# Graph attention with each node of a tile on its own partition, a shorter index selection, and a tail of whole tiles

**Profiler page.** The page is one execution under the profiler, slowest core; times in us unless marked ns, Lnnn a source line. Parts: engine busy times, 40 slices in busy tenths (PEclk is TensorE's granted clock), DMA queues, the critical chain, the costliest instruction groups (busy, mean ns, idle before and its releaser), DMA issues.

```text
span 5896.3 us, 39197 instructions
## 1 busy us (share of the span) xinstructions
PE 2851.2 (48%) x10076; PEld 1822.7 (31%) x10076; DVE 2924.5 (50%) x6428; ACT 1467.7 (25%) x1490; POOL 3310.0 (56%) x3204
## 2 busy tenths in 40 slices
PE   1221254445555545545454544544445554445569
PEld 0111133323333323323233323333323333333346
DVE  4443554445544545445464444554445544546455
ACT  3111122222212222222221222222222222222124
POOL 5676745665456565555645556555665556564530
PEclk6555566666666666666666666666666666666689
DMA  6444433444334443334533445433444334443330
GB/s 253 144 152 125 158 118 131 144 160 137 128 127 140 152 162 122 122 128 149 167 122 122 136 140 167 144 108 127 145 159 155 123 120 134 142 158 115 128 103 26
DMA packets 228380, 809.25 MB, mean 137 GB/s; under 512 B 59461, under 2 KB 60362, under 8 KB 207818
## 3 DMA queue, kind: packets, MB, share of 16 engines
q0 software_dynamic: 153600, 419.64, 23.6%
q1 hardware_dynamic: 56298, 321.92, 15.0%
q10 hardware_dynamic: 18432, 67.12, 2.8%
HBM read 690.99 MB, written 119.54 MB: 137 GB/s over the span
## 4 chain that ended last, share of the span: by engine, by line
another core or an unknown queue 29%; DVE 25%; PE 19%; issue 18%; ACT 4%; POOL 2%; DVEq 2%; DMA 1%; ACTq 0%; SPq 0%; POOLq 0%
DVE near L821 9%; PE acc L1293 7%; DVE top L750 4%; DVE key L756 3%; DVE wgt L909 3%; PE bank L1234 3%; POOL near L459 2%; PE bank L1215 2%; DVE lin L843 1%; PE bank L1250 1%; ACT nm_t L506 1%; DVEq L859 1%; PE pen L1282 1%; PE pen L1279 1%
## 5 line engine op out<-in xcount | busy, mean ns | idle before, releaser
L459 POOL DMA_INDIRECT near<-table_dram,idx x3200 | 3309.8, 1034 | 2370.3 <-DVE agg L824 1342.7
L1293 PE MATMUL acc<-hid,wgt 128*128 (+1 forms) x4096 | 1233.7, 453 | 411.2 <-issue 383.5
L909 DVE SCALAR_TENSOR_TENSOR wgt<-pen,a_slope,lin 128x512 f32<-128x512 f32 x512 | 365.1, 746 | 1953.0 <-remote 1802.0
L1293 PEld LDWEIGHTS acc<-hid,wgt 128*128 128x128 f32 x4096 | 918.5, 230 | 625.6 <-issue 468.7
L821 DVE TENSOR_TENSOR near<-near 128x3072 f32<-128x3072 f32 (+3 forms) x512 | 865.9, 1691 | 127.8 <-issue 53.6
L539 ACT ACTIVATE lin<-a_b,a_rise 128x512 f32<-128x512 f32 x468 | 320.2, 718 | 1968.8 <-DVE wgt L909 1682.7
L1279 PE MATMUL pen<-m_r,ones_b 3*128 3x512 bf16 x468 | 231.4, 494 | 991.1 <-DVE wgt L909 746.6
L1234 PE MATMUL bank<-w_sb,h_t 128*128 128x256 f32 x1024 | 460.9, 628 | 410.0 <-issue 276.7
L506 ACT ACTIVATE nm_t<-adj_i,big_c 128x2048 bf16<-128x2048 int32 x128 | 497.0, 3933 | 4.3 <-DMA adj_i<-in_adj_dram 4.3
L1234 PEld LDWEIGHTS bank<-w_sb,h_t 128*128 128x128 f32 x1024 | 314.5, 322 | 514.4 <-issue 425.6
L750 DVE MAX8 top<-key 128x8 f32<-128x256 f32 x1024 | 383.2, 414 | 55.1 <-remote 32.6
(11 more groups left out here) (143 smaller groups left out, 2271.6 us busy)
## 6 DMA issues: line engine op xcount, KB each, us to landing
adj_i<-in_adj_dram SPq DMA_DIRECT2D x128, 1024.0 KB
nmask_dram<-nm_t ACTq DMA_DIRECT2D x128, 512.0 KB
nm_q<-nmask_dram SPq DMA_DIRECT2D x29, 2048.0 KB
near<-table_dram,idx POOLq DMA_INDIRECT x3200
h_q<-table_dram SPq DMA_DIRECT2D x32, 512.0 KB
x_q<-in_x_dram SPq DMA_DIRECT2D x32, 512.0 KB
xmid_dram<-x_q SPq DMA_DIRECT2D x32, 512.0 KB
o_q<-xmid_dram SPq DMA_DIRECT2D x32, 512.0 KB
```

Source lines behind the costliest of these rows:

```text
L459: pool.indirect_dma_start(out=near[:, t % 2, k, :], out_offset=None, in_=table, in_offset=bass.IndirectOffsetOnAxis(ap=idx[:, t, k:k + 1], ...
L909: nc.vector.scalar_tensor_tensor(wgt[:, c % 2, i * QR:(i + 1) * QR], pen[:, i, :], a2_slope[:, j:j + 1], lin[:, i, :], ALU.add, ALU.add).t ...
L1293: mm = nc.tensor.matmul(acc[:, t, 0:C + 1], wgt[:, c % 2, i * QR + t * P:i * QR + (t + 1) * P], hid[:, bass.ds(batch * NJ + j, 1), 0:C + 1 ...
```

**Old kernel.**

| what | value |
| --- | --- |
| median of 3 executions | 5925.04 us (5919.44 to 5930.97) |
| the profiled execution: its own time | 5898.12 us |
| the profiled execution: its span in the trace | 5896.3 us |
| TensorE busy | 2851.2 us (48%) |
| VectorE busy | 2924.5 us (50%) |
| ScalarE busy | 1467.7 us (25%) |
| GpSimd busy | 3310.0 us (56%) |
| software-driven DMA queue (the gather) | 419.64 MB, 23.6% of 16 engines |
| hardware-driven queues q1 and q10 | 321.92 and 67.12 MB, 15.0% and 2.8% |

**Computes.**

```python
def _layernorm(x, axis=-1, eps=1e-5):
    m = jnp.mean(x, axis=axis, keepdims=True)
    v = jnp.var(x, axis=axis, keepdims=True)
    return (x - m) / jnp.sqrt(v + eps)

def _L0_gnn_ref(A, X, W, b):
    ...
    scores = jnp.where(mask, pri, neg_inf)
    vals, idx = jax.lax.top_k(scores, S)
    valid = vals > neg_inf
    feats = jax.vmap(lambda x, i: x[i])(X, idx)
    feats = jnp.where(valid[..., None], feats, neg_inf)
    agg = feats.max(axis=2)
    degree = mask.sum(axis=-1)
    agg = jnp.where((degree <= S)[..., None], jnp.maximum(agg, 0.0), agg)
    h = jnp.concatenate([X, agg], axis=-1)
    return jax.nn.relu(jnp.einsum('bnf,fo->bno', h, W) + b)

def _L1_gnn_ref(x, mask, W, a, bias):
    ...
    hidden = jnp.einsum('bni,oi->bno', x, W)
    av = jnp.einsum('bno,ko->bnk', hidden, a)
    attn = av[..., 0][:, :, None] + av[..., 1][:, None, :]
    attn = jax.nn.leaky_relu(attn, negative_slope=0.2)
    attn = jnp.where(mask > 0, attn, attn - 1e12)
    attn = jax.nn.softmax(attn, axis=-1)
    return jnp.einsum('bnm,bmo->bno', attn, hidden) + bias

h = jnp.maximum(_layernorm(x), 0.0)
x = x + _L0_gnn_ref(adj, h, L0_gnn_W, L0_gnn_b)
h = jnp.maximum(_layernorm(x), 0.0)
x = x + _L1_gnn_ref(h, adj, L1_gnn_W, L1_gnn_a, L1_gnn_bias)
```

**Change tried.** Three things are changed together.

1. Attention of a quad is done tile by tile, with the 128 nodes of a tile on the partitions and all 2048 neighbours on the free axis. TensorE forms the neighbour scores plus the non-edge penalty in two halves of 1024 columns (`scores`), ScalarE makes the leaky part (`rises`), DVE subtracts and takes the row maximum in one pass (`arguments`), ScalarE takes the exponential of 2048 columns with the row sum (`exponents`), TensorE transposes the weights in blocks of 128 (`turn_chunk`), ScalarE copies them out of PSUM (`copy_turned`), and TensorE multiplies (`product_chunk`). DVE ends each tile with a reciprocal and one fused multiply-add (`attended`). The bias of layer 1 is added in the projection. The masks are loaded back tile by tile.
2. The selection of indices works on float words with an offset, so that a few conversion and mask operations fall away, and its second rounds look at 200 columns in place of 256.
3. The tail works through whole tiles (`UNITS`), two quads of it split by columns into a part that is known early and a part that is known late.

```diff
--- before.py
+++ after.py
...
+UNITS = [(LAST - 4, t, WHOLE) for t in range(T)]
+UNITS += [(LAST - 3, t, FIRST) for t in range(T)] + [(LAST - 2, 0, FIRST)]
+EARLY = len(UNITS)
+UNITS += [(LAST - 3, t, SECOND) for t in range(T)] + [(LAST - 2, 0, SECOND)]
+UNITS += [(LAST - 2, t, WHOLE) for t in range(1, T)]
+UNITS += [(a, t, WHOLE) for a in (LAST - 1, LAST) for t in range(T)]
...
+            def copy_turned(k, slot):
+                act.wait_ge(turned, k + 1)
+                act.wait_ge(wgt_used, k + 1)
+                nc.scalar.activation(wgt[:, slot, :], turn[:, :], ACT.Copy).then_inc(wgt_made, 1)
+            def rises(a, t):
+                for h in range(2):
+                    act.wait_ge(y_made, 2 * (T * a + t) + h + 1)
+                    nc.scalar.activation(args[:, t % 2, h * HALF:(h + 1) * HALF], score(h), ACT.Relu,
+                                         bias=a1_c[:, t:t + 1], scale=-RISE / SLOPE).then_inc(rise_made, 1)
+            def exponents(a, t):
+                act.wait_ge(max_made, T * a + t + 1)
+                nc.scalar.activation(args[:, t % 2, :], args[:, t % 2, :], ACT.Exp, bias=nmax[:, t:t + 1],
+                                     accum_out=den[:, t:t + 1]).then_inc(exp_made, 1)
...
-                nc.vector.tensor_scalar(top_i[:, :], top[:, :, :].rearrange("p u k -> p (u k)"), 0.0, None, ALU.max
-                                        ).then_inc(ix_step, 1)
-                dve.wait_ge(ix_step, ix_n.next())
-                words_i = top_i[:, :].unsqueeze(2).to_broadcast([P, 2 * TOP, GB])
-                powers = pow_i[:, :].unsqueeze(1).to_broadcast([P, 2 * TOP, GB])
-                nc.vector.tensor_tensor(bits[:, :].rearrange("p (k j) -> p k j", j=GB), words_i, powers,
+                words = TOP + SW
+                picked = top[:, :, :].rearrange("p u k -> p (u k)")[:, 0:words].unsqueeze(2)
+                picked_i = picked.bitcast(I32).to_broadcast([P, words, GB])
+                picked = picked.to_broadcast([P, words, GB])
+                powers = pow_i[:, :].unsqueeze(1).to_broadcast([P, words, GB])
+                place = cst[:, C_J:C_J + GB].unsqueeze(1).to_broadcast([P, words, GB])
+                flat = lambda x: x.rearrange("p u g -> p (u g)")[:, 0:words * GB]
+                by_word = lambda x: x.rearrange("p (k j) -> p k j", j=GB)
+                nc.vector.tensor_tensor(by_word(bits[:, 0:words * GB]), picked_i, powers,
                                         ALU.bitwise_and).then_inc(ix_step, 1)
                 ix_n.next()
-                nc.vector.tensor_scalar(high_i[:, :], top_i[:, :], (2 ** GB - 1) ^ 0xFFFFF, None, ALU.bitwise_and
-                                        ).then_inc(ix_step, 1)
+                nc.vector.scalar_tensor_tensor(by_word(flat(key2[:, :, :])), picked, GB / WORD, place,
+                                               ALU.mult, ALU.subtract).then_inc(ix_step, 1)
                 dve.wait_ge(ix_step, ix_n.next())
-                high = high_i[:, :].unsqueeze(2).to_broadcast([P, 2 * TOP, GB])
-                place = cst[:, C_J:C_J + GB].unsqueeze(1).to_broadcast([P, 2 * TOP, GB])
-                nc.vector.scalar_tensor_tensor(
-                    key2[:, :, :].rearrange("p u (k j) -> p (u k) j", j=GB), high, GB / 2.0 ** GB, place,
-                    ALU.mult, ALU.subtract).then_inc(ix_step, 1)
-                dve.wait_ge(ix_step, ix_n.next())
-                nc.vector.scalar_tensor_tensor(
-                    key[:, :, :].rearrange("p u g -> p (u g)"), bits[:, :], 0.0,
-                    key2[:, :, :].rearrange("p u g -> p (u g)"), ALU.is_gt, ALU.mult).then_inc(ix_step, 1)
+                nc.vector.scalar_tensor_tensor(flat(key[:, :, :]), bits[:, 0:words * GB], 0.0, flat(key2[:, :, :]),
+                                               ALU.is_gt, ALU.mult).then_inc(ix_step, 1)
                 between()
                 dve.wait_ge(ix_step, ix_n.next())
-                top_rounds(key, ix_n, second)
+                top_rounds(key[:, :, 0:SW * GB], ix_n, second)
             def index_write(pair, ix_n):
-                nc.vector.tensor_scalar(miss[:, :, :], top[:, :, :], 0.0, code[:, 1:2], ALU.is_equal, ALU.mult
-                                        ).then_inc(ix_step, 1)
-                dve.wait_ge(ix_step, ix_n.next())
-                nc.vector.scalar_tensor_tensor(idx[:, 2 * pair:2 * pair + 2, :], miss[:, :, :], code[:, 0:1],
-                                               top[:, :, :], ALU.add, ALU.subtract).then_inc(idx_ready, 1)
+                nc.vector.tensor_scalar(idx[:, 2 * pair:2 * pair + 2, :], top[:, :, :], -1.0, code[:, 0:1],
+                                        ALU.mult, ALU.add).then_inc(idx_ready, 1)
                 dve.sem_clear(ix_step)
...
+            def argument(slot, made, side, c0, c1, to):
+                dve.wait_ge(rise_made, made)
                 dve.nop(nofuse=True)
+                out = args[:, slot, c0:c1]
+                nc.vector.tensor_tensor_reduce(out=out, in0=out, in1=score(side)[:, 0:c1 - c0], scale=1.0,
+                                               scalar=-3.0e38, op0=ALU.subtract, op1=ALU.max, accum_out=to
+                                               ).then_inc(y_free, 1)
+            def arguments(a, t):
+                n = T * a + t
+                for h in range(2):
+                    argument(t % 2, 2 * n + h + 1, h, h * HALF, (h + 1) * HALF, pmax[:, t, h:h + 1])
+                dve.wait_ge(y_free, 2 * n + 4)
+                nc.vector.tensor_scalar(nmax[:, t:t + 1], pmax[:, t, 0:1], pmax[:, t, 1:2], -1.0, ALU.max, ALU.mult
+                                        ).then_inc(max_made, 1)
+            def attended(a, t):
+                n = T * a + t
+                dve.wait_ge(wgt_used, NC * (n + 1) + 2)
+                if t == 0:
+                    dve.wait_ge(x1_in, 16 * (a + 1))
+                nc.vector.reciprocal(rden[:, t:t + 1], den[:, t:t + 1]).then_inc(out_step, 1)
+                dve.wait_ge(out_step, n + 1)
+                nc.vector.scalar_tensor_tensor(o_q[:, t, :], acc[:, 0:C], rden[:, t:t + 1], o_q[:, t, :],
+                                               ALU.mult, ALU.add).then_inc(acc_read, 1)
...
                 gathered(0)
-                if "attend" in stages:
-                    attend_setup(a, lo)
+                argued(0)
                 finished(0)
                 gathered(1)
-                if "index" in stages:
-                    index_words(s + 1, 0)
-                attended(0)
-                def after_first():
-                    finished(1)
-                    attended(2)
-                if "index" in stages:
-                    index_write(0, woven(after_first, 1, 3))
-                    index_words(s + 1, 1)
-                else:
-                    attended(1)
-                    after_first()
-                    attended(3)
+                ix_n = Count(2)
+                index_words(s + 1, 0)
+                ended(0)
+                index_rounds(ix_n, lambda: finished(1), lambda r: argued(1) if r == 0 else None)
+                index_write(0, ix_n)
+                index_words(s + 1, 1)
                 gathered(2)
-                attended(4)
-                finished(2)
-                rest = "index" in stages and lo < LAST - 1
-                if rest:
-                    ix_n = woven(lambda: attended(6), 5, 7)
-                else:
-                    attended(5, 6, 7)
+                ended(1)
+                argued(2)
+                ix_n = Count(2)
+                index_rounds(ix_n, lambda: finished(2), lambda r: None,
+                             lambda r: (ended(2), argued(3)) if r == 1 else None)
                 gathered(3)
-                if rest:
-                    index_write(1, ix_n)
-                if "attend" in stages:
-                    attend_end(a, near_out)
+                index_write(1, ix_n)
+                ended(3)
                 finished(3)
-                if "gather" in stages:
-                    statistics_of_step(s, stages)
...
+            def score_piece(side, first, width, batch, non_edges):
+                banks = range(width // QR)
+                for j in banks:
+                    nc.tensor.matmul(big[:, 2 * side + j, :], ones_b[:, :],
+                                     a2_r[:, bass.ds(batch * N + first + j * QR, QR)], start=True, stop=False)
+                for j in banks:
+                    mm = nc.tensor.matmul(big[:, 2 * side + j, :], ident_b[:, :],
+                                          non_edges[:, first + j * QR:first + (j + 1) * QR], start=False, stop=True)
+                mm.then_inc(y_made, 1)
+            def scores(a, t):
+                n = T * a + t
+                pe.wait_ge(nm_in[t], 16 * (a + 1))
+                for h in range(2):
+                    pe.wait_ge(y_free, 2 * n + h + 1)
+                    score_piece(h, h * HALF, HALF, (a % RING) // QB, nm_q[:, t, :])
```

(134 more changed lines are left out.)

802 lines of the change are left out of this document (262 added, 540 removed).

**Predicted.** The prediction took the loop's cycle of GpSimd's gather and DVE's folding to bound the kernel, not an engine. From 5925 us it took 355 (23 steps x 15.5), added 20 for the tail: 5590 us, range 5250 to 5830.

**Effect.** Change in run time: +9.6%.

The kernel after takes 6484.94 us (median of 8, 6468.03 to 6506.1), the kernel before 5921.84 us (median of 8). The ratio is 1.096, with a 95% interval of 1.0936 to 1.0984: 563 us slower. The profiled execution of after has a span of 6514.5 us against 5896.3 us.

The account below looks back on a forecast made before the run.

Parts of the forecast that it names:

- What bounds the kernel: In the loop: a cycle binds, not an engine; GpSimd idled 2370.3 us, mostly for DVE's folds, DVE 1953.0 us before attention's sums.
- DVE loses some 15 us of work a quad: Sixteen sums a quad (11.9 us), set-up and some index work leave DVE; eight half-width maxima cost about the four replaced.
- The stalls fall by a quarter, since DVE meets TensorE at fewer places: DVE meets TensorE at eight halves and four ends, not sixteen sums; 67 us a quad of stalls falls by about a quarter.
- The count of steps: Stalls were shared as 1953/29 a quad; the saving was counted as 23 steps x 15.5 = 355 us.
- the 67 us a quad: DVE's stalls before the sums of attention, taken as 1953/29 us a quad.
- the pace without attention: Gather loop: 160 us a quad before attention begins against 182 us with it, so attention costs 22 us.
- TensorE carries nearly the same number of matmuls: On TensorE, the change was said to leave the number of matmuls nearly the same.
- The tail costs 20 us: Tail taken as TensorE-bound (89.95 busy us of 100); 16 more matmuls a quad plus wider ones add about 20 us.
- The way to the other side: DVE blocks at tile ends for TensorE and ScalarE, delaying maxima: 187 us a step, about 6050 us; slower had chance 0.18.
- ScalarE's waits for adjacency loads: In the case for a slower kernel, TensorE and ScalarE also wait for adjacency loads, prolonging DVE's block at tile ends.

**Why the prediction was wrong.**

I forecast 5590 us (5250 to 5830) and got 6484.94 us. The cause of the slowdown is the turning of the weights in attention, and mainly its sixteen round trips a quad between TensorE and ScalarE. Without transposes and copies the changed kernel took 5726.23 us, 0.9723 of before; with all the transposes and copies done but nobody waiting for them it took 1.0089 of before; with every round trip kept and about a quarter of that work it took 1.0841; as it was written, 1.096. So the round trips are worth 8.7 points of the ratio. Each round trip is TensorE into one PSUM bank, ScalarE out of it, TensorE again, and DVE's next maximum, which frees a gather buffer, stands in order behind the tile that these trips delay.

Point by point:

- **What bounds the kernel: right.** I said that the loop is bound by the cycle of gather and maxima, not by an engine. GpSimd's wait for maxima went from 1342.7 to 2109.2 us while DVE had less to do; it was 1758.6 us with a quarter of the turning's work, 1440.4 us with all of it and nobody waiting, and 1300.1 us with the turning left out, which is also the order of those kernels' ratios (1.096, 1.0841, 1.0089, 0.9723).
- **DVE loses some 15 us of work a quad: right.** Its busy time fell by 526 us, 16.4 us for each of 32 quads. No gain from it shows in the total, and no run separates what it is worth; it may be part of the 2.8% by which the kernel without the turning beat the kernel before. In the steps before attention begins the leaner index selection moved nothing either: the first attention starts at 641 us before and at 645 us after.
- **The stalls fall by a quarter, since DVE meets TensorE at fewer places: the step that failed.** I counted meetings of DVE with TensorE and left out those of ScalarE with TensorE, of which the change adds sixteen a quad inside the path to each tile's end. TensorE stood idle for 1504.7 us before the transposes, 1213.7 of it for ScalarE's copies, and DVE for 977.1 us at the tile ends. The attending step went from 182.4 to 203.1 us, where I had 167. The saving was too large even apart from the trips: with the turning left out altogether the step took 175.2 us.
- **The count of steps: wrong, by a misreading of the program.** A graph has 2048 nodes and so four quads, not eight. Attention lags by four quads, runs in steps 4 to 30, 27 steps, and five whole quads are attended in the tail; the description of the kernel ahead of the prediction has this wrong too. My 23 and 29 steps should both have been 27. DVE's idle time before the sums of attention was 1849 us within these steps, some 68 us each, so the 67 us a quad that I worked with was close, by luck: it shared out the whole 1953 us, tail included, over two steps too many. The window that I took for the pace without attention held steps with it: without attention a step takes 139 us (416 us for the three steps from 225 to 641 us), and attention cost some 44 us a step, not 22. With the direction wrong this was not what decided.
- **TensorE carries nearly the same number of matmuls: right, and beside the point.** The profile's page counts 10076 before and 10603 after, 5% more. The difference was in who waits between them.
- **The tail costs 20 us: too small.** The tail went from 175 to 208 us and the last gathering quad before it from 156 to 176 us. I had taken the tail for bound by TensorE's work; with the turning left out the two took 162 and 157 us, so the loss here is the turning's too.
- **The way to the other side** had the right mechanism, DVE blocked at each tile's end until TensorE and ScalarE are done, and priced it at 187 us a step; it was 203.1. I gave it a chance of 0.18 because I saw one wait a tile in it, and not the four trips that feed each wait. ScalarE's waits for adjacency loads, which I named with it, play little part: it stood idle for only 18.7 us in all before it made masks of them. Moving the waits about doesn't help either: with both masks of a pair moved ahead of the copies, and the index words ahead of the products, DVE's wait for the words fell from 816.4 to 387.6 us, its wait at the tile ends rose from 977.1 to 1664.7 us, and the kernel took 1.1118 of before.

Why a round trip costs so much here is shown in part. With one gather in 25 issued, the changed kernel took 4136.37 us and the kernel before 3822.92 us: the new form is 313 us longer by itself (127.0 against 116.1 us a step, 210 against 175 us in the tail). That this is the chain of trips follows from the program and is not shown, since no run left the turning out there. The other 250 us of the 563 appear only beside the full gather, where a copy started 16.5 us after the end recorded for the transposes that it waited for. The Trainium skill, page "Perfetto Trace Analysis", section "Summary: the profiler window per engine type", says that TensorE's recorded window ends at an estimated end and hides the semaphore's propagation. The trace agrees in kind: nothing in TensorE's rows shows the 16.5 us. Whether the signal comes late or something else holds the waiting engine back stays open.

A remedy stays untried. The Trainium skill, page "Perfetto Trace Analysis", section "Optimizing Tensor Performance", advises rotating independent matmul groups through different PSUM banks, so that their evacuation overlaps the next group. In this case's trace one bank takes all transposes, and TensorE waited 1213.7 us for it to be emptied; no run here shows that a second one would win time. And four banks hold the scores and one each the sums, layer 0's two stages and the transposes, so that a second bank would have to come from one of those.

**What to carry to other kernels.**

Count the handovers on the path to the point where the bottleneck's buffer comes free, between all engines and not only with the one that looks late; here sixteen trips a quad between TensorE and ScalarE cost 8.7% of the former time, while from 16 us a quad less work on DVE no gain shows in the total. To price a stage, run it twice: once with its work and no waits, once with its waits and little work. And when moving a wait forward only makes the next one longer, as it did with the index words, look for the cause further back in the chain.

**What the runs showed of the hardware that was not expected.**

In both kernels the engines that wait for TensorE start long after the recorded end of its matmuls while the gather runs. In the kernel before, DVE stood 18.63 us in front of a sum that it began at 3113.33 us and whose matmuls were recorded until 3097.7 us. Before such sums it stood 1953.0 us in all, and 171.4 us with one gather in 25. In the kernel after, ScalarE's copies waited 680.0 us on "remote" releases; one stood 17.71 us and began at 3290.62 us, where its transposes were recorded until 3274.1 us. The traffic in the 36 us from 3264 us on, in 40 slices (busy tenths of the DMA engines, then GB/s):

```profile
DMA  3199854314422532452244144320000000000000
GB/s 91 55 182 250 355 228 150 96 50 146 137 55 100 146 96 68 128 146 68 77 146 109 55 128 146 68 77 0 0 0 0 0 0 0 0 0 0 0 0 0
```

The traffic stops at 3264 + 27 x 0.9 = 3288.3 us, and the held copy started 2.3 us later. But a hold doesn't need that stop to end. The copy ahead of it began at 3272.31 us, 5.3 us after its transposes, in the middle of this traffic, and the sum that was held for 18.63 us began while GpSimd went on issuing a gather every 1.25 us.

Nor is it TensorE's signals alone. For the statistics of the layer norm DVE runs a chain of short instructions, each of which waits for DVE's own last one. One of their rows in the kernel after:

```profile
L735 DVE SCALAR_TENSOR_TENSOR nwt<-nwt,var 128x8 f32<-128x8 f32 (+2 forms) x102 | 17.5, 171 | 89.9 <-DVE nwt L733 55.1 <-remote 19.3 <-issue 14.5
```

The four lines of that chain (three repeated, one at its end) stood 270.4 us in the kernel after, 24.3 us in the kernel before, and 11.7 us in the kernel after with one gather in 25. From 3327 to 3338 us in the kernel after, instructions of 0.17 us began mostly 1.4 us apart, where at 3047 us in the kernel before they began 0.20 us apart, the gather going on there too. So instructions that reach an engine late are a rival to signals that do, and no run here tells the two apart. This chain isn't what made the loss: it stood only 40.9 us in the kernel with all round trips and a quarter of the work, which was still 8.4% over the kernel before.
